# Layer 1 attention: the exponentials run 20 steps behind the row maxima instead of 22

## What was changed

```diff
-LAG = 22
+LAG = 20
 END = STEPS + LAG
```

## The computation

```python
# attention: 4 sequences of 1024 tokens, 16 heads of 8 columns
attn = jnp.einsum('bhqd,bhkd->bhqk', q, k) * scale
attn = jax.nn.softmax(attn, axis=-1)          # subtracts the maximum of each row
out = jnp.einsum('bhqk,bhkd->bhqd', attn, v)
out = out.transpose(0, 2, 1, 3).reshape(b, t, d)
return out @ Wo.T + bo
# experts: n=4, t=1024, k = 2 * t / 8 = 256
probs = jnp.transpose(jax.nn.softmax(scores, axis=-1), (0, 2, 1))
g, m = jax.lax.top_k(probs, k)
xin = jax.vmap(lambda xb, mb: xb[mb])(x, m)
h = jnp.einsum('nekf,efd->nekd', jax.nn.gelu(jnp.einsum('nekd,edf->nekf', xin, w1)), w2)
out = jnp.zeros((n * t, d)).at[flat_idx].add((g[..., None] * h).reshape(-1, d))
```

## The kernel as it stood

| what | value |
|---|---|
| time, median of 3 | 1721.14 us (1719.87 to 1721.33) |
| profiled execution: its own time | 1722.47 us |
| its span | 1720.7 us |
| mean granted clock | 0.91 |
| TensorE busy | 1401.7 us (81%) |
| VectorE busy | 1363.1 us (79%) |
| ScalarE busy | 996.0 us (58%) |
| GpSimd busy | 695.6 us (40%) |

### One profiled run, no edit

The page is one execution under the profiler, slowest core; times in us unless marked ns, Lnnn a source line. Parts: engine busy times, 40 slices in busy tenths (PEclk is TensorE's granted clock), DMA queues, the critical chain, the costliest instruction groups (busy, mean ns, idle before and its releaser), DMA issues.

```text
span 1720.7 us, 21211 instructions
## 1 busy us (share of the span) xinstructions
PE 1401.7 (81%) x7736; PEld 584.8 (34%) x7736; DVE 1363.1 (79%) x2231; ACT 996.0 (58%) x1249; POOL 695.6 (40%) x425
## 2 busy tenths in 40 slices
PE   4778888967957873668899888898999889899866
PEld 2544454444434442112223233232333232333211
DVE  7599899899979997998888777868777878777611
ACT  4256665755665640016666656666656666576686
POOL 0399389768449611004212235222256222221220
PEclk8699999989989985559999999999999999999988
DMA  8344455144134324001212104121203211210120
GB/s 269 113 170 139 135 185 184 57 165 165 62 112 171 110 65 122 1 20 38 68 33 45 33 3 116 20 39 33 45 13 113 37 27 32 45 33 8 20 66 21
DMA packets 76291, 134.71 MB, mean 78 GB/s; under 512 B 10806, under 2 KB 44598, under 8 KB 76086
## 3 DMA queue, kind: packets, MB, share of 16 engines
q1 hardware_dynamic: 61596, 116.57, 21.4%
q0 software_dynamic: 14592, 16.79, 5.2%
HBM read 107.51 MB, written 32.11 MB: 81 GB/s over the span
## 4 chain that ended last, share of the span: by engine, by line
PE 39%; DVE 31%; issue 13%; ACT 13%; POOL 3%; DMA 1%; SPq 0%; DVEq 0%; POOLq 0%; ACTq 0%
DVE top L1483 11%; PE ps L2006 10%; PE ps L1984 6%; ACT big L985 6%; DVE h_ring L1143 6%; PE ps L1994 4%; PE ps L2055 4%; DVE hc_ring L1150 3%; PE ps L2065 3%; POOL h_ring L504 3%; PE ps L1721 2%; DVE places L1463 2%; PE ps L1833 1%; PE ps L1712 1%; DVE xc L1130 1%
## 5 line engine op out<-in xcount | busy, mean ns | idle before, releaser
L1483 DVE TENSOR_REDUCE top<-ps 128x1 f32<-128x512 f32 x1024 | 646.5, 683 | 185.8 <-PE ps L1984 182.4
L985 ACT ACTIVATE big<-ps 128x1024 f32<-128x1024 f32 x512 | 493.7, 1027 | 321.6 <-PE ps L1994 319.8
L504 POOL TENSOR_TENSOR h_ring<-dtx,b_ring 128x1024 f32<-128x1024 f32 x128 | 305.5, 2402 | 184.8 <-DVE y L1240 84.0
L1984 PE MATMUL ps<-k_op,q_op 48*128 48x512 bf16 x1024 | 278.8, 413 | 79.9 <-DVE top L1483 73.8
L1143 DVE TENSOR_TENSOR_SCAN h_ring<-ps,h_ring 128x1024 f32<-128x1024 f32 x128 | 289.7, 2280 | 17.2 <-POOL h_ring L504 11.0
L2006 PE MATMUL ps<-big,v_grp 128*32 128x512 f32 x2048 | 287.8, 635 | 4.7 <-ACT o_T L993 4.0
L639 POOL DMA_INDIRECT acc_dram<-y_out,row x64 | 100.7, 1573 | 422.0 <-DVE y_out L1529 382.1
L1994 PE MATMUL ps<-q_op,k_op 51*128 51x512 bf16 x1024 | 206.2, 402 | 53.8 <-ACT big L985 38.8
L1984 PEld LDWEIGHTS ps<-k_op,q_op 48*128 48x128 bf16 x1024 | 66.3, 94 | 394.0 <-DVE top L1483 326.2
L710 ACT ACTIVATE ps<-dt_,a_neg 128x1024 f32<-128x1024 f32 x128 | 143.1, 1127 | 85.2 <-DVE h_ring L1143 83.9
L1721 PE MATMUL ps<-hc_ring,ident 128*128 128x512 f32 x384 | 184.8, 606 | 0.0
(11 more groups left out here) (234 smaller groups left out, 1629.9 us busy)
## 6 DMA issues: line engine op xcount, KB each, us to landing
b_ring<-b_dram SPq DMA_DIRECT2D x128, 512.0 KB, 3.8
q_op<-ops_dram SPq DMA_DIRECT2D x32, 192.0 KB, 3.5
k_op<-ops_dram SPq DMA_DIRECT2D x32, 192.0 KB, 4.5
ops_dram<-qk_parts SPq DMA_DIRECT2D x7, 768.0 KB, 3.6
w<-in_w POOLq DMA_DIRECT2D x16, 256.0 KB, 3.6
ops_dram<-qk_parts SPq DMA_DIRECT2D x7, 512.0 KB, 4.5
x_all<-in_x SPq DMA_DIRECT2D x4, 512.0 KB, 6.6
xn_all<-slots_dram SPq DMA_DIRECT2D x4, 512.0 KB, 6.0
```

The source lines that it names most:

```text
L504: nc.gpsimd.tensor_tensor(h_sb[i], dtx[:, h], b_sb[i], ALU.mult).then_inc(S("bx_ready"), 1)
L985: A(big[r % 2][:, 2 * pair:2 * pair + 2].rearrange("p j c -> p (j c)"), banks(bank, 2), ACT.Exp, scale=HD ** -0.5).then_inc(S("exp_done"), 1)
L1483: V.tensor_reduce(top2[:, c, h * NBLK + k:h * NBLK + k + 1], b_, AX_X, ALU.max).then_inc(S("top_done"), 1)
L1984: M(bank("top_done", n + 1), q_op[r, o, k * P:(k + 1) * P], k_op[r, o, cols[c]], start=True, stop=True).then_inc(S("s_ps"), 1)
```

## Forecast, written ahead of the run

VectorE was taken to set the pace before 753 us, TensorE between 775 and 1640 us, ScalarE and TensorE by turns after the last maximum. The terms -4.0 + 1.5 + 2.0 = -0.5 us gave 1720.5 us, range 1713 to 1727 us.

## Timing with the edit

About level: a run takes 0.42% more time than it did.

| what | before | after |
|---|---|---|
| time, median of 6 | 1720.51 us (1717.64 to 1721.33) | 1727.26 us (1724.34 to 1730.18) |
| ratio | | 1.0042 (95% interval 1.0028 to 1.0056) |
| span of the profiled execution | 1720.7 us | 1728.4 us |
| mean granted clock there | 0.91 | 0.903 |

The change made the kernel slower by 6.75 us, 0.4%; the forecast of 1720.5 us is 6.8 us short and the time lies just above its range. The instructions are the same in number.

The account below looks back on a forecast made before the run.

Parts of the forecast that it names:

- Tail: After the last maximum: two steps of 2.0 us each come off, so 4.0 us go.
- Exponentials in steps 20 and 21: Two tail steps' exponentials move to where VectorE is bound by splitting, picking and preparing the gates; 1.5 us put back.
- Waits: Shorter way for the maxima: fifth group some 1.8 us less cover, two or three others may wait; 2 us for all.
- The moved windows: Moved feed windows change which maxima fall beside which expert step, by a few us in either direction; not in the sum.
- strongest way to slower: Loads come too late in most of the 15 later groups, 0.5 us each on TensorE, not caught up; about 1727 us.

## Afterwards

### Why the prediction was wrong

**The main cause.** The change took two steps from the time between a group's last maximum and the first product that needs the maxima. In the fifth group of heads TensorE then stood for 5.20 us until their load had landed, in the eighth and ninth for 2.56 and 0.69 us: 8.45 us where one wait of 2.83 us had been. With the wait put off by four steps in every group, and the rows with the maxima left out of the products of those steps, the kernel took 1715.8 us instead of 1727.3; with the same done in the fifth group alone 1716.6 us, against 1726.5 us for the changed kernel beside it.

As a sum over the runs: the windows in which the table hands out the maxima, counted from step 20 with the exponentials still 22 behind, give -5.8 us (1715.5 against 1721.3); bringing the exponentials two steps nearer without any wait for the load adds 0.3 (1715.8); the waits add 11.5 (1727.3). That is +6.0 us, where 6.75 were measured between the medians.

**Tail: the forecast of 4.0 us off was right as far as it went.** From the start of the last maximum to the end it is 82.9 us before and 78.0 after, 4.9 us less.

**Exponentials in steps 20 and 21: forecast 1.5 us back, in the end about all of the tail's gain.** The forecast had priced the exponentials of the two steps in which the thresholds are split. With the exponentials 20 behind and no wait the kernel took 1715.8 us; with the exponentials 22 behind, the same windows of maxima and no wait, 1715.5 us. In their traces the last maximum comes 954.3 and 949.5 us after the first: 4.8 us in the loop against 4.5 us won in the tail. By the split of the second group's maxima into bf16 parts 1.5 us of it were there, just what was forecast; after that the difference goes up and down (0.8 us at the fifth group, 3.4 at the eighth), and one trace each doesn't say where it arises. A likely reason, not shown, is that the work of those two steps was moved and not removed, in a kernel where TensorE is 81% busy. With the split of the thresholds two steps ahead of the first exponentials the kernel took 1726.2 us, which is 1.1 us less than the changed kernel and 0.4 less than its repeat, no clear gain.

**Waits: forecast 2 us on all groups. This is the step that failed, and its term was mis-sized twice.** First the bare waits. For the fifth group the forecast took 1.8 us more from the feed table's costs, and 2.4 came (5.20 against 2.83). It had that group's work beside the load shrink from 3.6 units of the table to 2.2; the entries of the table from the turning of the maxima to the wait come to 3.5 and 1.55, of which 0.9 is the turning of the expert rows in step 84, which the wait now stands ahead of. That two or three other groups might begin to wait was seen too, but 0.2 us was left for them in the sum, and 3.25 came in the eighth and ninth. Together 5.6 us. Second, the price of a wait. The loop came out 13.7 us longer with the waits than without, for 8.45 us of standing. The fifth group's wait of 5.2 us stretched the time from the split of its maxima to that of the sixth group's from 62.3 to 72.2 us, by 9.9 us, and a second execution of the same kernel has 72.2 us again. The wait of the eighth costs less beyond itself: 3.7 us net for 2.56, from the sixth group's split to the ninth's.

Most of what lies beyond the bare wait is TensorE at half clock. Changed kernel, timeline: the first value product after the wait, then the third one, then the two projections:

```profile
984.38 1.04 PE L1994 MATMUL ps<-q_op,k_op 51*128 51x512 bf16 x4 [5.20 <-DMA q_op<-top_dram]
985.35 1.93 PE L2006 MATMUL ps<-big,v_grp 128*32 128x512 f32 x8
...
991.85 1.06 PE L2006 MATMUL ps<-big,v_grp 128*32 128x512 f32 x8
...
1009.53 3.78 PE L1833 MATMUL ps<-xnT_all,w_qk 128*128 128x512 f32 x4
...
1017.46 2.61 PE L1833 MATMUL ps<-xnT_all,w_qk 128*128 128x512 f32 x4
```

The same projections with the wait put off in every group:

```profile
1001.09 1.99 PE L1833 MATMUL ps<-xnT_all,w_qk 128*128 128x512 f32 x4
...
1005.92 1.99 PE L1833 MATMUL ps<-xnT_all,w_qk 128*128 128x512 f32 x4
```

The value product right behind the wait takes 1.93 us, one a few steps on 1.06: that is 1.2 and 2.4 GHz, and the granted clock is 0.70 over 985 to 990 us and 1.00 over the ten us that follow. The Trainium skill, "TensorE: Matmul & The Clock Gate", section "HAM oscillation — how this bites in real kernels", describes this for a loop in which TensorE waits for a DMA: the clock falls, and the next piece of work starts slow. The trace agrees with the 1.93 us. Counted from the store of the fifth group's maxima to DRAM, the turning of the attention output starts 21.96 us later with the wait and 16.02 without (5.9 us, the wait and the slow start), and the output projection 40.08 and 30.19 us later. The remaining 4.0 us arise between them, where the granted clock falls a second time, 25 us behind the wait. Stretches of the changed kernel, then of the one with the wait put off (columns: stretch, length, busy time and count of PE, PEld, DVE, ACT, POOL, granted clock, DMA share, GB/s):

```profile
990.00:1000.00 10.00, 9.08 (x51) 2.52 (x44) 6.08 (x12) 7.73 (x8) 0.00 (x0) 1.00 0.01 2
...
1010.00:1020.00 10.00, 9.76 (x25) 2.56 (x25) 3.59 (x6) 2.94 (x3) 0.00 (x0) 0.56 0.00 0
```

```profile
1000.00:1010.00 10.00, 9.13 (x52) 4.20 (x51) 6.33 (x14) 4.06 (x4) 0.85 (x1) 1.00 0.00 0
1010.00:1020.00 10.00, 9.11 (x55) 2.31 (x54) 7.27 (x13) 6.20 (x7) 9.71 (x6) 0.83 0.01 2
```

TensorE's work in the two kernels is the same, in the same order. The projections lie in 1009 to 1020 us of the first and in 1001 to 1008 us of the second, so 0.56 stands against 1.00; the 0.83 behind it is a later fall that both have. Just ahead of the fall lie the small products of the token lists, with TensorE busy 4.32 of 5 us.

A fall at this place does not need the wait. The first projection took 3.54 us with the windows alone moved, 3.62 with the exponentials 22 behind and the wait put off, and 3.57 with only the fifth group's wait put off, none of which has a wait in this group. The first of them, whose lines are numbered one higher:

```profile
1001.39 3.54 PE L1834 MATMUL ps<-xnT_all,w_qk 128*128 128x512 f32 x4
...
1007.77 1.99 PE L1834 MATMUL ps<-xnT_all,w_qk 128*128 128x512 f32 x4
```

What only the three traces with the full wait have is a longer fall: the value product between the projections takes 1.93 us instead of 1.06, and the second projection 2.55 to 2.61 us instead of the 1.99 of the five other traces. Why is not settled. That the loss belongs to the wait rests on the stretch between the two splits: 72.2, 72.1 and 72.2 us in the three traces with the full wait, 62.3, 62.5 and 62.2 us in the three that have no wait at all, and 63.9 us with only the fifth's put off. Those last 1.6 us over 62.3 are about what the slow first projection costs, so the price of the 5.2 us is 8.3 to 9.9 us.

**The moved windows: named in the forecast, without a sign.** They were worth 5.8 us by themselves: with the windows counted from 20 and the exponentials still 22 behind the kernel took 1715.5 us against 1721.3 before. One reason is that the old wait of 2.83 us in the fifth group is gone there (that stretch is 62.2 instead of 66.7 us); what else they give is not shown. So the shorter lead cost about 11.8 us (1727.3 - 1715.5, from different sessions), and better windows hid half of it.

**The forecast's strongest way to slower, 1727 us, had the right time and the wrong shape.** It had small waits in most groups; it was three groups, one of them with over half of the sum.

### What to carry over

A lead between a producer and a consumer in another engine's order is judged by its shortest case, not by the mean: list, for each hand-over, how much work the waiting engine has beside the round trip (here 2.5 us for a way of 7.7 us), and treat every one below the round trip as a wait. On TensorE count such a wait as more than its bare length, here 8.3 to 9.9 us for 5.2 us in one group and 3.7 for 2.56 in another, and test it by putting the wait off in that group alone. Where one constant sets both a lead and a schedule, give them two names and move them one at a time: the same windows with the old lead were 5.8 us faster than the kernel before, the changed kernel 6.75 us slower.

### What was not expected of the hardware

TensorE's clock fell a second time some 25 us behind the wait (granted clock 0.56 in 1010 to 1020 us), though TensorE was 9 of 10 us busy at full clock between. A fall behind the products of the token lists is in seven of the eight traces, three of them without a wait in this group; with the full wait it lasted through two projections in each of three traces, without it through one at most.

The runs of one and the same kernel differ by their clock. The six runs of the changed kernel spread by 5.8 us, and their spans go with the mean granted clock: 1722.5 us at 0.911, 1725.3 at 0.907, 1728.4 at 0.903. With the windows alone moved, two of ten runs took 1700 and 1701 us at 0.916 and 0.915, and seven 1715 to 1717 us at 0.904 to 0.906, a difference larger than any effect told here.
